# One Silu activation for the gate of a state-space scan, in place of a tanh and a VectorE combination

## What was changed

Before, ScalarE makes v = z / 2 with an Identity activation and th = tanh(v) in a second activation three steps later, and VectorE makes (th + 1) * v. After, ScalarE makes silu(z) in one activation, one step after where the Identity stood; the bias is twice what it was (a small GpSimd addition before the stage). GpSimd's product with y waits for this activation. The waits on the buffer that held the tanh, which the layer norm also used, go.

```diff
-            nc.gpsimd.tensor_tensor(rstdx[:, :, 0], rstd[:, :, 0], powers[:, 2:3].broadcast_to([P, T]), ALU.mult).then_inc(rstd_done, 1)
             nc.gpsimd.tensor_tensor(nbz[:, :, 0], rstd[:, :, 0], powers[:, 1:2].broadcast_to([P, T]), ALU.mult).then_inc(rstd_done, 1)
+            pool.wait_ge(rstd_done, 3)
+            nc.gpsimd.tensor_tensor(nbz[:, :, 0], nbz[:, :, 0], mv[:, :, 0], ALU.mult).then_inc(rstd_done, 1)
             pool.wait_ge(rstd_done, 4)
-            nc.gpsimd.tensor_tensor(nbz[:, :, 0], nbz[:, :, 0], mv[:, :, 0], ALU.mult).then_inc(rstd_done, 1)
+            nc.gpsimd.tensor_tensor(nbz[:, :, 0], nbz[:, :, 0], nbz[:, :, 0], ALU.add).then_inc(rstd_done, 1)
...
                 i -= 3 if j else 0
-                if name == "act" and i == 2:
+                if name == "act" and i == 3:
                     self.past(eng, "vtr_done", b * NJ if j else b * NJ - NJ)
-                    nc.scalar.activation(v, X[:, g, :], ACT.Identity, bias=nbz[:, g, 0:1],
-                                         scale=rstdx[:, g, 0:1]).then_inc(self.S["z_done"], 1)
-                if name == "act" and i == 5:
-                    self.past(eng, "z_done", g + 1)
-                    self.past(eng, "zg_done", g)
-                    if not first:
-                        used = b * NJ - NJ + (j + 1 if j else 0)
-                        self.past(eng, "xtr_done", used)
-                        self.past(eng, "xn_out", used * 16)
-                    nc.scalar.activation(self.zth, v, ACT.Tanh).then_inc(self.S["zt_done"], 1)
-                if name == "dve" and i == 5:
-                    self.past(eng, "zt_done", g + 1)
-                    nc.vector.scalar_tensor_tensor(v, self.zth, 1.0, v, ALU.add, ALU.mult).then_inc(self.S["zg_done"], 1)
+                    nc.scalar.activation(v, X[:, g, :], ACT.Silu, bias=nbz[:, g, 0:1],
+                                         scale=rstd[:, g, 0:1]).then_inc(self.S["z_done"], 1)
                 if name == "pool" and i == 8:
                     eng.wait_ge(self.y_done, g + 1)
-                    self.past(eng, "zg_done", g + 1)
+                    self.past(eng, "z_done", g + 1)
                     nc.gpsimd.tensor_tensor(v, v, Y[:, g, :], ALU.mult).then_inc(self.S["v_done"], 1)
...
-                gates = max(r - 1, 0) if not (isinstance(b, int) and b == B) else 0
-                self.past(dve, "zg_done", b * NJ + gates)
                 nc.vector.tensor_scalar(self.xn, X[:, t0 + r, :], mvr[:, r, 0:1], rstd[:, t0 + r, 0:1],
```

More of the change, by code:

```diff
@@ L167, in program @@
         rstd = sb("rstd", [P, T, 1])
-        rstdx = sb("rstdx", [P, T, 1])
         ident = sb("ident", [P, P])
@@ L875, in __init__ @@
                 self.w = w
-                made_by = {"dve": "zg_done x_done st_done mv_done xn_done h1_done h_done lg_read added",
-                           "act": "z_done zt_done xT_done s_done hT_done",
+                made_by = {"dve": "x_done st_done mv_done xn_done h1_done h_done lg_read added",
+                           "act": "z_done xT_done s_done hT_done",
                            "pe": "vtr_done xtr_done g_done u_done lg_done htr_done d_done",
@@ L885, in __init__ @@
                 self.xn, self.xT, self.sg, self.hT = wk(12), [wk(13), wk(14)], wk(15), wk(16)
-                self.zth = self.xn
                 self.v = [wk(17), wk(18), wk(19), big[:, 2 * NS * L:2 * NS * L + 512]]
```

## What the kernel has to compute

```python
def _layernorm(x): return (x - m) / jnp.sqrt(v + 1e-5)          # m, v over the last axis
def scan_part(ctx, z, ...):
    u = silu(conv(in_proj(ctx)) + conv_b); dt, Bm, Cm = x_proj(u)
    delta = softplus(dt_proj(dt) + dt_proj_b); A = -exp(A_log)
    state = state * exp(delta * A) + (delta * u) * Bm           # along the sequence
    y = sum over the 16 states of state * Cm, + D * u
    return swapaxes(y * silu(z), 1, 2)
x = x + scan_part(ctx, _layernorm(x), L0 ...);  x = x + ffn0(_layernorm(x))
x = x + scan_part(ctx, _layernorm(x), L1 ...);  x = x + ffn1(_layernorm(x))
```

## Where the time went without the edit

| | |
|---|---|
| measured, median of 3 runs | 2226.2 us (2221.89 to 2227.01) |
| span of the profiled execution | 2226.5 us |
| TensorE busy | 1926.7 us, 87% |
| VectorE (DVE) busy | 1385.3 us, 62% |
| ScalarE (ACT) busy | 851.1 us, 38% |
| GpSimd (POOL) busy | 1051.2 us, 47% |
| VectorE in 170 to 760 us, where the gates run | 542.03 of 590.00 us |
| ScalarE in 170 to 760 us | 316.68 us |
| GpSimd in 170 to 760 us | 411.07 us |

### One profiled run, no edit

One profiled execution on the slowest core, in us unless ns is written; L12 is line 12 of the kernel. 1 busy time (PEld: TensorE's weight loads), 2 busy tenths in 40 slices (PEclk: granted clock), 3 DMA queues, 4 the chain that ended last, 5 costly groups with the idle time before them and its releaser, 6 DMA issues. The chain is left out here.

```text
span 2226.5 us, 18705 instructions
## 1 busy us (share of the span) xinstructions
PE 1926.7 (87%) x5143; PEld 881.5 (40%) x5143; DVE 1385.3 (62%) x1896; ACT 851.1 (38%) x1372; POOL 1051.2 (47%) x923
## 2 busy tenths in 40 slices
PE   8846778779788796589999994999999999999997
PEld 2211233334233242134444442545445555555553
DVE  6799999889889989678888886563311111111100
ACT  5746555546464543555655551110011111111111
POOL 0057776666676665777777775110651110111111
PEclk9968799899899998599999997899999999999999
DMA  5098300302303102558769666212656665666554
GB/s 198 25 310 193 151 10 13 149 15 78 121 13 118 48 10 113 189 212 310 282 221 353 237 217 226 72 57 86 215 161 183 183 181 165 170 186 173 181 164 150
DMA packets 102626, 341.64 MB, mean 153 GB/s; under 512 B 16944, under 2 KB 17968, under 8 KB 84480
## 3 DMA queue, kind: packets, MB, share of 16 engines
q1 hardware_dynamic: 89008, 312.09, 40.8%
q0 software_dynamic: 13520, 28.40, 5.8%
HBM read 276.53 MB, written 65.74 MB: 154 GB/s over the span
## 5 line engine op out<-in xcount | busy, mean ns | idle before, releaser
L608 POOL TENSOR_TENSOR work<-work,big 128x512 f32<-128x512 f32 x512 | 654.3, 1284 | 225.6 <-DVE bank L661 224.4
L511 PE MATMUL bank<-work,ident 128*128 128x512 f32 x936 | 530.8, 679 | 205.0 <-DVE work L641 165.6
L661 DVE TENSOR_TENSOR_SCAN bank<-bank,work 128x512 f32<-128x512 f32 x512 | 624.9, 1221 | 97.2 <-POOL work L608 49.7
L570 ACT ACTIVATE bank<-work,An 128x512 f32<-128x512 f32 x512 | 347.9, 690 | 322.6 <-DVE work L641 321.1
L511 PEld LDWEIGHTS bank<-work,ident 128*128 128x128 f32 x936 | 173.0, 208 | 509.7 <-DVE work L641 344.0
L641 DVE TENSOR_TENSOR work<-bank,big 128x512 f32<-128x512 f32 x512 | 343.9, 672 | 9.4 <-PE bank L511 9.2
L1717 PE MATMUL bank<-Y,big 128*128 128x512 f32 x528 | 257.9, 592 | 0.0
L1555 POOL DMA_INDIRECT out_rows<-Y,meta x39 | 61.3, 1571 | 374.1 <-ACT Y L1229 273.4
L1252 DVE SCALAR_TENSOR_TENSOR work<-work,bank 128x352 f32<-128x352 f32 (+1 forms) x62 | 35.9, 579 | 302.0 <-ACT work L1242 302.0
L1018 PE MATMUL bank<-W,work 128*128 128x512 f32 x384 | 191.7, 603 | 0.0
L1731 PE MATMUL bank<-big,W 128*128 128x512 f32 x352 | 168.3, 592 | 0.0
(11 more groups left out here) (248 smaller groups left out, 2367.1 us busy)
## 6 DMA issues: line engine op xcount, KB each, us to landing
big<-bc_d SPq DMA_DIRECT2D x64, 1024.0 KB, 6.7
work<-gate SPq DMA_DIRECT2D x39, 704.0 KB, 4.2
work<-up SPq DMA_DIRECT2D x39, 704.0 KB, 4.1
W<-gate SPq DMA_DIRECT2D x23, 1024.0 KB, 4.9
W<-up SPq DMA_DIRECT2D x23, 1024.0 KB, 5.1
W<-down SPq DMA_DIRECT2D x23, 1024.0 KB, 5.4
work<-down SPq DMA_DIRECT2D x39, 512.0 KB, 3.7
work<-xs_d SPq DMA_DIRECT2D x62, 256.0 KB, 4.8
```

The source lines that it names most:

```text
L511: nc.tensor.matmul(YS[:, :], ident[:, :], hC[ring(g * NS + u[0])], start=v == 0, stop=v == len(units[g]) - 1).then_inc(sum_done, 1)
L570: nc.scalar.activation(H[i % 4][:, :], delta[g % 2], ACT.Exp, scale=An[vb // B][:, g % NJ, i:i + 1]).then_inc(dA_done, 1)
L608: nc.gpsimd.tensor_tensor(dBu[i % 2], du[g % 2], Bb[:, i, :], ALU.mult).then_inc(dBu_done, 1)
L661: nc.vector.tensor_tensor_scan(H[i % 4][:, :], H[i % 4][:, :], dBu[i % 2], 0.0, ALU.mult, ALU.add).then_inc(scan_done, 1)
```

## Forecast, written ahead of the run

The prediction took VectorE to set the pace where the gates run; 29 us of table loads less 22 us of removed VectorE work made it 7 us slower, 2233 us, range 2219 to 2244.

## On the chip

Change in run time: +0.21%.

The changed kernel takes 2232.49 us (median of 20 runs) beside 2227.62 us before (20 runs): a ratio of 1.0021, 95% interval 1.0014 to 1.0027, so 4.9 us slower, less than the 0.3% at which the forecast divides its cases.

What follows compares the result with a forecast made beforehand.

Steps and rivals of the forecast that it cites:

- 29 us of loads: Cost to VectorE of the Silu's table loads: 2.7 us in three first-batch gates, 2.3 us in nine others.
- 22 us of VectorE work: Saving where the gates run: the combination of about 1.38 us goes from VectorE in each of 16 gates.
- a loss of over 0.3%: Outcome for the whole kernel: slower than before by over 0.3%, chance 0.50.
- VectorE sets the pace where the gates run: From 170 to 760 us VectorE's scan and product fill each step; it waits 17.7 us for GpSimd, 5.7 us for ScalarE.
- Silu sits in a table of its own: Assumed for ScalarE at each gate: Silu shares no table, like Ln, so each gate adds two loads, 2.6 us.
- 2.7 us for each of the three gates in the first batch's groups: Step 6, just ahead of the Ln: ScalarE has no gap there, so VectorE feels the full 2.7 us per gate.
- 2.3 us for each of the other nine: Gates j = 1 to 3 after the first batch: 2.3 us each, as more VectorE work beside the scan gives slack.
- In the four gates with j = 0 the loads are hidden and the saving stays: Step 3, ahead of the preparation: with three exponentials in hand the loads cost VectorE nothing and the saving stays.

## Afterwards

### Why the prediction was nearly right

The forecast was 2233 us, a loss of 7 us, as 29 us of loads less 22 us of VectorE work. The kernel measured 2232.49 us, a loss of 4.9 us. The case that the forecast held likeliest was a loss of over 0.3%; the loss is 0.21%. The mechanism was right. That the total came so near is in part luck: the loads cost some 24 us and not 29, the work that went gave some 19 us and not 22, and the two misses partly cancel; and 7 us were added to a before of 2226.2 us, which over 20 runs is 2227.62.

**The main cause.** ScalarE's Silu is not in the table that holds Exp and Tanh, so each of the 16 gates (one to a group of the first layer's scan, for a batch and a channel block j = 0 to 3) brings two table loads of 1.28 us. In the 12 gates with j = 1 to 3 they fall just before the Ln of the softplus and its own two loads, where ScalarE has no idle time and VectorE is soon out of exponentials. VectorE then waits: 30.7 us for ScalarE in the gates' stretch instead of 5.7. This eats the 22.1 us of VectorE work that the change takes away. It is shown from both sides. With Tanh in place of Silu in the same instruction, which changes the gate's value and leaves out its loads, the kernel took 2209.47 us, 19.2 us less than before (2228.65 us on that chip). With only the Silu put into the kernel before, its tanh and combination kept, it took 2254.48 us, 25.8 us more.

**"VectorE sets the pace where the gates run": right.** With the 22.1 us of its work taken away and no load added (Tanh in place of Silu) the kernel gained 19.2 us, some nine tenths, with an interval from 12 to 21 us; the profiled executions differ by 22.3 us (2226.5 against 2204.2).

**"Silu sits in a table of its own": an assumption, and right in what the sum needs.** No row of before showed a Silu; the argument was only that Ln costs two loads and tanh none. After, there are 16 loads at the Silu and 16 more at the exponentials behind it, so Silu is not with Exp. Whether it is alone in its table or shares that of the Ln no run shows, as an exponential always stands between the two. The Trainium skill, "ScalarE: Activation LUTs", section "Table sets: the hidden batching unit", names exp and tanh as members of one set, and the trace before agrees: its tanh among exponentials has no load.

**"2.7 us for each of the three gates in the first batch's groups": right for the wait on ScalarE.** VectorE's waits for ScalarE before the scans of these three groups sum to 10.7 us (0.73 + 2.75, 0.73 + 2.75, 1.00 + 2.74) where they were 2.75 us (1.01, 1.01, 0.73): 2.65 us a gate. By the Trainium skill, "ScalarE: Activation LUTs", section "What ACT_TABLE_LOAD costs", one switch of tables is about 2.66 us with its drain, so two would be an estimated 5.3 us; the 2.65 us measured for two do not bear the drain out.

The groups themselves grew by more. With 2.65 us more of waits and 1.3 us less for the combination each should have grown by about 1.3 us; they grew by 2.1, 2.3 and 1.5 us (from 32.20, 32.19 and 32.21 to 34.31, 34.49 and 33.71). In the first two, waits for TensorE came on top that were not there before, 0.75 us and this one:

```profile
213.16 0.69 DVE L640 TENSOR_TENSOR work<-bank,big 128x512 f32<-128x512 f32 x1 [0.93 <-PE bank L510]
```

The forecast had no term for them. What causes them stays open: the kernel with Tanh has such a wait (1.04 us) in the first of these groups without any load at the gate, and the one with the loads alone has at most 0.16 us.

**"2.3 us for each of the other nine": too much, and the term that was mis-sized.** Outside the first batch VectorE waited 19.5 us for ScalarE after (0.5 us in the groups with the gates of j = 0 taken out) and 2.93 us before, so 1.84 us a gate, 16.6 us for the nine and not 20.7. Batches after the first have layer norms, residual sums and the shared expert between the scans, and these differ from group to group. Waits of the second batch, in the timeline of VectorE of the kernel after:

```profile
326.36 1.23 DVE L660 TENSOR_TENSOR_SCAN bank<-bank,work 128x512 f32<-128x512 f32 x1 [2.17 <-ACT bank L569]
366.21 1.23 DVE L660 TENSOR_TENSOR_SCAN bank<-bank,work 128x512 f32<-128x512 f32 x1 [0.79 <-ACT bank L569]
399.01 1.23 DVE L660 TENSOR_TENSOR_SCAN bank<-bank,work 128x512 f32<-128x512 f32 x1 [0.90 <-ACT bank L569]
403.57 1.23 DVE L660 TENSOR_TENSOR_SCAN bank<-bank,work 128x512 f32<-128x512 f32 x1 [2.75 <-ACT bank L569]
```

With j = 1 the group waits 2.17 us, with j = 2 only 0.79, with j = 3 3.65 us, of which 0.91 was there before. One figure for all nine hid this. The group of j = 2 even became shorter, from 38.3 to 37.5 us between its two updates of Y (VectorE's instruction that writes a group's output). Its combination had also been the longest: the mean of 1.38 us stands for 0.91 us with j = 1, 1.83 us with j = 2 and 1.4 us with j = 3 in the batches after the first.

**"In the four gates with j = 0 the loads are hidden and the saving stays": mostly.** A whole group of this kind, from one update of Y to the next, went from 35.30 to 34.56 us: 0.74 us less, where the combination had taken 1.30 us (its start to that of the scan behind it). Some of it leaked out by a way that the forecast did not look at: VectorE's product waits longer for TensorE. The likely way is this. The loads hold up the two activations that read the next group's projection out of PSUM, TensorE may not overwrite that bank before they have, and VectorE needs TensorE's sums to have its buffers back. One line of VectorE's timeline, first before, then after:

```profile
275.10 0.69 DVE L641 TENSOR_TENSOR work<-bank,big 128x512 f32<-128x512 f32 x1 [0.98 <-PE bank L511]
```

```profile
281.78 0.69 DVE L640 TENSOR_TENSOR work<-bank,big 128x512 f32<-128x512 f32 x1 [1.35 <-PE bank L510]
```

That the loads lengthen this wait is seen across kernels: it was 0.98 us and three times 1.1 us before, is 1.35 us in all four groups of this kind in the changed kernel, and was, with Tanh in place of Silu, 0.16, 1.11, 0.72 and 0.78 us. The chain by which they do so is read from the code; no run took it apart.

**The sum.** 25.0 us of waits for ScalarE less 22.1 us of work is 2.9 us; the profiled executions differ by 2.7 us, the medians by 4.9. The 2.9 and the 2.7 agree in part by accident. Within the profiles the last gate group ends 6.4 us later (773.07 against 766.66; 0.4 us of it stood at the first of these groups already) and the last scan begins only 3.9 us later (1356.8 against 1352.9). So more than 2.9 us was lost where the gates run, part of it to the waits for TensorE above, and 2.5 us were given back later. Of these, 1.5 come from one group of layer 1 that has no gate (from 40.30 to 38.77 us); why it did so, and whether every execution does, stays open.

**What was left on the table.** With the Silu of j = 1 to 3 moved from step 6 to step 11 of the group, and its 32 loads all kept, the kernel took 2207.56 us, 21.1 us less than before (ratio 0.9912, 0.9895 to 0.9928), and VectorE waited 3.9 us for ScalarE. The kernel without the gate's loads took 2209.47 us, the same within the intervals. The same loads that cost some 24 us in one place cost nothing that the time shows in the other.

### What to carry to other kernels

Before swapping an activation function, count the table loads that it brings among its neighbours, not only the instructions it removes: here one activation in place of two came with two loads, and so made three instructions on ScalarE. Then ask where in the loop they fall. An engine with much idle time on average still has a stretch with none, and a burst there is passed on to the pacing engine, while the same burst where the engine waits for a free buffer is hidden by how far it has run ahead (VectorE's waits for ScalarE: 30.7 us against 3.9 us here).

### What the runs showed of the hardware

- A table load took 1.283 us each time, whichever function it was for. Nothing overlapped it: the Silu began 1.30 us after its load began, while activations in a row begin about 0.1 us before the last one ends (0.08 to 0.11 in the same group). A pair of loads and the 0.81 us Silu between them held ScalarE for 3.42 us (213.87 to 217.29).
- The function itself made next to no difference: the same instruction with a scale and a bias from memory took 0.81 us as Silu, 0.80 us as Tanh and 0.80 us as Identity.
- Ln and Exp, used in turns, cost two loads a group here in every kernel.
